# Two attention and expert layers: first weights split once and copied per tile by DMA, deeper gather rings

**Trace summary.** One profiled execution on the slowest core, in us unless ns is written; L12 is line 12 of the kernel. 1 busy time (PEld: TensorE's weight loads), 2 busy tenths in 40 slices (PEclk: granted clock), 3 DMA queues, 4 the chain that ended last, 5 costly groups with the idle time before them and its releaser, 6 DMA issues.

```text
span 1275.8 us, 29814 instructions
## 1 busy us (share of the span) xinstructions
PE 1049.0 (82%) x11227; PEld 811.5 (64%) x11227; DVE 821.1 (64%) x1982; ACT 656.4 (51%) x1206; POOL 765.7 (60%) x824
## 2 busy tenths in 40 slices
PE   4799999999889866899678889999888777997600
PEld 3567667667566656898665556666555566996600
DVE  5878887888898636355456777777775444554322
ACT  1467767767555444455354577776553343553200
POOL 1788888888667550565616776775342513665276
PEclk9899999999998959899897999999895587998855
DMA  9000000000000021232400000000000111332422
GB/s 248 1 3 2 11 2 11 11 2 10 4 9 10 2 65 32 59 82 74 63 22 22 20 16 23 24 24 14 1 10 9 40 48 40 77 77 67 63 68 80
DMA packets 56270, 46.01 MB, mean 36 GB/s; under 512 B 13570, under 2 KB 48258, under 8 KB 56130
## 3 DMA queue, kind: packets, MB, share of 16 engines
q0 software_dynamic: 9088, 18.63, 7.0%
q1 hardware_dynamic: 44690, 23.89, 6.6%
q10 hardware_dynamic: 2352, 1.58, 0.5%
HBM read 27.56 MB, written 16.52 MB: 35 GB/s over the span
## 4 chain that ended last, share of the span: by engine, by line
PE 56%; DVE 20%; POOL 7%; ACT 5%; issue 5%; DMA 4%; DVEq 1%; ACTq 1%; SPq 0%; POOLq 0%
PE PS L1924 7%; PE PS L1608 7%; PE PS L1701 5%; PE PS L1610 5%; PE PS L1762 5%; PE PS L1609 5%; POOL got L674 5%; PE PS L1683 3%; PE PS L1690 2%; DVE M L900 2%; DVE M L908 2%; PE PS L1742 2%; DMA xg<-normed,source 2%; PE PS L1666 1%; ACT minus L1498 1%
## 5 line engine op out<-in xcount | busy, mean ns | idle before, releaser
L1362 ACT ACTIVATE PT<-PS 128x768 f32<-128x768 f32 x256 | 206.9, 808 | 138.3 <-PE PS L1865 84.7
L560 POOL TENSOR_SCALAR_AFFINE_SELECT PT<-PT 128x512 f32<-128x512 f32 x256 | 179.2, 700 | 139.4 <-ACT PT L1362 138.8
L573 POOL DMA_INDIRECT xg<-normed,source x156 | 157.0, 1006 | 148.4 <-DVE source L1046 57.8
L1393 ACT ACTIVATE hid<-PS,b_cols 128x256 f32<-128x256 f32 x312 | 122.2, 474 | 110.1 <-PE PS L1610 109.4
L674 POOL DMA_INDIRECT got<-expert_rows,slot_of x128 | 123.1, 962 | 76.1 <-DMA expert_rows<-y_rows 29.1
L1924 PE MATMUL PS<-W,hid 128*128 x1248 | 159.9, 284 | 0.1
L1924 PEld LDWEIGHTS PS<-W,hid 128*128 128x128 f32 x1248 | 154.9, 201 | 0.5 <-issue 0.5
L1608 PE MATMUL PS<-xg_hi,w_hi 128*128 128x256 f32 x312 | 101.2, 324 | 33.3 <-DVE xg_lo L1111 33.3
L1701 PE MATMUL PS<-PT,v_aug 128*32 128x256 f32 (+1 forms) x2048 | 120.0, 356 | 1.9 <-POOL PT L560 1.9
L1683 PE MATMUL PS<-causal_b,ident_b 128*128 128x256 bf16 x512 | 105.6, 291 | 15.5 <-DVE q_aug L1207 14.9
L1610 PE MATMUL PS<-xg_lo,w_hi 128*128 128x256 f32 x312 | 94.2, 302 | 0.0
(11 more groups left out here) (302 smaller groups left out, 3122.9 us busy)
## 6 DMA issues: line engine op xcount, KB each, us to landing
expert_rows<-y_rows SPq DMA_DIRECT2D x78, 128.0 KB, 1.8
normed<-xn SPq DMA_DIRECT2D x16, 256.0 KB, 2.3
xg<-normed,source POOLq DMA_INDIRECT x156
W<-in_L_ffn_w_dram SPq DMA_DIRECT2D x1, 2048.0 KB, 13.8
got<-expert_rows,slot_of POOLq DMA_INDIRECT x128, 2.6
out_dram<-X SPq DMA_DIRECT2D x8, 256.0 KB, 2.5
b_rows<-in_L_ffn_b_dram SPq DMA_DIRECT2D x2, 512.0 KB, 3.5
C_prep<-const_dram ACTq DMA_DIRECT2D x1, 458.0 KB
```

The lines of the kernel that those rows point to most:

```text
L560: nc.gpsimd.affine_select(out=diagonals, in_=diagonals, pattern=[[0, 4], [1, P]], compare_op=ALU.is_ge, fill=0.0, base=0, channel_multipli ...
L573: nc.gpsimd.indirect_dma_start(out=xg[:, i % 4, b_, :], out_offset=None, in_=normed if i >= EARLY else normed[0:NH * P, :], in_offset=bass ...
L1362: s.activation(PT[:, unit % 2, pair, :, :, :], PS[:, 4:6, 0:3 * P].rearrange("p h (a q) -> p a h q", q=P), ACT.Exp).then_inc(m["exp_done"], 1)
L1393: ins = s.activation(hid[:, r % 2, k, :], h_bank[r % 2][k // 2][:, k % 2 * ROWS:(k % 2 + 1) * ROWS], ACT.Gelu, bias=b1_cols[:, bass.ds(e * ...
```

**Timings so far.**

| what | before |
|---|---|
| device time, median | 1279.75 us |
| profiled execution, its time / its span | 1277.65 us / 1275.8 us |
| busy: PE, DVE, ACT, POOL | 1049.0, 821.1, 656.4, 765.7 us |
| mean granted TensorE clock | 0.885 |
| chain that ended last: PE, DVE, POOL, ACT, DMA | 56%, 20%, 7%, 5%, 4% |
| first matmul of up-projection, stage 1 | 461.42 us |
| last matmul group L1924: stage 1 / stage 2 starts | 647.57 / 1205.94 us |
| two successive result gathers in the tail start | 1247.53, 1248.77 us |

**Task.**

```python
x = x + attn_a(layernorm(x), ...)      # x: 16 x 256 tokens of 128, 16 heads, causal
x = x + ffn(layernorm(x), ...)
x = x + attn_b(layernorm(x), ...)
x = x + ffn(layernorm(x), ...)         # the same expert weights again

def ffn(x):                            # E = 8 experts, D = 128, F = 512, TOP_K = 2
    flat = x.reshape(-1, D)            # T = 4096 tokens
    logits = flat @ gate_w + gate_b
    topv, topi = lax.top_k(logits, 2)
    topw = softmax(topv)
    for each expert e:
        h = gelu(flat @ W1e + b1e)     # approximate=False
        out += (h @ W2e + b2e) * routing weight of e
    return out
```

**Modification.** For each stage the first weights of all eight experts are split once, in four pieces of two experts, by ScalarE (high) and VectorE (low), before the first tile. For every tile SyncE's queue then copies the expert's high and low part, 256 KB each, from these two large buffers within the on-chip memory into rings of four. The row ring grows from four tiles to eight, the ring of results from 8 to 16 gathers, and a stage issues 24 result gathers instead of 16. Exp for the second half's weights moves from tile 0 to tile 37.

```diff
+AHEAD = 8
+BY_DMA = TILES
+RING = 4 * CT
-RESULTS_AT = FIRST_DONE + 5
-RESULTS = 4 * CT
-HIGH_BY_ACT = EARLY + 1
+RESULTS_AT = FIRST_DONE + AHEAD + 1
+ADDED_AT = FIRST_DONE + 5
+RESULTS = 6 * CT
...
+                def weights(i):
+
+                    if i == EARLY:
+                        sp.wait_ge(me["slots_ready"], 2)
+                    e = sp.value_load(expert_of[0:1, bass.ds(i, 1)], min_val=0, max_val=E - 1)
+                    for ring, every in ((w1_hi, every_hi), (w1_lo, every_lo)):
+                        sp.dma_start(ring[:, i % 4, :].bitcast(F32), every[:, bass.ds(e * F, F)].bitcast(F32)).then_inc(me[f"sent{i % 4}"], 16)
...
-                for c in range(NCH):
+                for c in range(NCH - 1):
                     keep(c, gate_norm_b(c))
+                sp.wait_ge(me["slots_ready"], 1)
+                sp.wait_ge(me["low"], E // 2)
+                for i in range(4):
+                    weights(i)
+                keep(NCH - 1, gate_norm_b(NCH - 1))
...
                 for i in range(TILES):
                     r = i % 4
+                    if i + 4 < BY_DMA:
+                        sp.wait_ge(me["up_ready"], i + 1)
+                        weights(i + 4)
                     sp.wait_ge(me["y_ready"], i + 1)
...
-                for i in range(4, TILES):
+                for i in range(AHEAD, TILES):
...
-                    pool.wait_ge(m["turned"], i - 3)
+                    pool.wait_ge(m["turned"], i - AHEAD + 1)
                     gather_rows(m, i)
...
+                    if i >= RESULTS_AT:
+                        gather_results(n, *results_at(i - RESULTS_AT))
+                for j in range(TILES - RESULTS_AT, RESULTS // 2):
+                    gather_results(n, *results_at(j))
...
+            def lows(m, k):
+
+
+                cols = slice(2 * k * F, 2 * (k + 1) * F)
+                dve.wait_ge(m["high"], k + 1)
+                v.tensor_tensor(every_lo[:, cols], W1[:, cols], every_hi[:, cols].bitcast(F32), ALU.subtract).then_inc(m["low"], 1)
...
+                    if s.kind == "turn":
+                        dve.wait_ge(experts_loaded, 32)
+                        lows(me, 0)
+                        lows(me, 1)
                     if s.kind == "out":
                         dve.wait_ge(m["freed_dve"], s.freed)
                         statistics(m, NCH - 1, 1 if n == "b" else 0)
-                        dve.wait_ge(experts_loaded, 32)
-                        for i in range(2):
-                            stage(me, i)
-                            split_rows(me, i)
+                        lows(me, 2)
+                        lows(me, 3)
+                        split_rows(me, 0)
+                        split_rows(me, 1)
...
+            def highs(m, k):
+
+                cols = slice(2 * k * F, 2 * (k + 1) * F)
+                s.activation(every_hi[:, cols], W1[:, cols], ACT.Copy).then_inc(m["high"], 1)
...
-                    if i == 0:
+                    if i == TILES - 2:
                         gap_exponent(n, 1)
```

More of the change, by code:

```diff
@@ L254, in gathers_at @@
     if c == 0:
-        return (2, range(2 * u, 2 * u + 2)) if u < 4 else (3, range(2 * u - 8, 2 * u - 6))
+        return (3, range(2 * u, 2 * u + 2)) if u < 4 else None
     return (c + 3, range(u, u + 1)) if c + 3 < NCH else None
@@ L262, in adds_at @@
     if c == 0:
-        return (2, range(2 * u - 2, 2 * u)) if 1 <= u < 5 else (3, range(2 * u - 10, 2 * u - 8)) if u else None
-    chunk, k = (c + 3, u - 2) if u >= 2 else (c + 2, u + 6)
-    return (chunk, range(k, k + 1)) if chunk < NCH else None
+        return (3, range(2 * u - 2, 2 * u)) if 1 <= u < 5 else None
+    return (c + 3, range(u - 2, u - 1)) if u >= 2 and c + 3 < NCH else (c + 2, range(u + 6, u + 7)) if u < 2 <= c < NCH - 2 else None
 def normal_at(unit):
@@ L272, in normal_at @@
     if c == 0:
-        return (2, norm_b(2), range(CT), 0) if u == 5 else None
+        return (2, norm_b(2), range(CT), 0) if u == 3 else None
     if u in (5, 6) and c + 2 < NCH:
@@ L285, in root_at @@
     if c == 0:
-        return (norm_b(2), 0) if u == 4 else None
+        return (norm_b(2), 0) if u == 2 else None
     if u == 3 and c + 2 < NCH:
@@ L295, in results_at @@
 def results_at(i):
-    k = 2 * (i - RESULTS_AT)
+    k = 2 * i
     return (k // (2 * CT), range(k % (2 * CT), k % (2 * CT) + 2)) if 0 <= k < RESULTS else None
@@ L375, in program @@
         source = sb("source", [P, BLOCKS], I32)
-        emap_f = sb("emap_f", [1, TILES, 3 * E])
         emap_s = sb("emap_s", [1, 4, TILES])
@@ L413, in program @@
         logit = sb("logit", [P, NT, E])
-        lane_hot = sb("lane_hot", [P, 2, P, NH], F16)
         block_hot = sb("block_hot", [P, 2, BLOCKS, NH], F16)
-        got = sb("got", [P, 2 * CT, D])
+        with ExitStack() as hot:
+            lane_hot = sb("lane_hot", [P, 2, P, NH], F16, hot)
+        got = sb("got", [P, RING, D])
+        emap_f = sb("emap_f", [1, TILES, 3 * E])
         with ExitStack() as att:
@@ L447, in program @@
         with ExitStack() as moe:
-            xg = sb("xg", [P, 4, RB, D], F32, moe)
+            xg = sb("xg", [P, AHEAD, RB, D], F32, moe)
             xg_hi = sb("xg_hi", [P, 2, ROWS], F32R, moe)
             xg_lo = sb("xg_lo", [P, 2, ROWS], F32R, moe)
-            w1_hi = sb("w1_hi", [P, 2, F], F32R, moe)
-            w1_lo = sb("w1_lo", [P, 2, F], F32R, moe)
             hid = sb("hid", [P, 2, FT, ROWS], F32, moe)
@@ L455, in program @@
             y_rows = sb("y_rows", [P, 4, RB, D], F32, moe)
+            sb("kept_free", [P, 800], F32, moe)
+            every_hi = sb("every_hi", [P, E * F], F32R, moe)
+            every_lo = sb("every_lo", [P, E * F], F32R, moe)
+            w1_hi = sb("w1_hi", [P, 4, F], F32R, moe)
+            w1_lo = sb("w1_lo", [P, 4, F], F32R, moe)
         PS = ctx.enter_context(nc.psum_tensor("PS", [P, 8, 512], F32))
@@ L484, in program @@
             "gap_ready", "exp_ready", "mask_ready", "rank_ready", "rank_copied", "hots_ready", "table_ready", "table_copied", "slots_ready",
-            "row0", "row1", "row2", "row3", "turned", "turned_hi", "split", "high", "staged", "up_ready", "gelu_ready",
+            "turned", "turned_hi", "split", "high", "low", "staged", *(f"sent{r}" for r in range(4)), "up_ready", "gelu_ready",
             "down_ready", "bias_ready", "y_ready", "stored0", "stored1", "stored2", "stored3",
-            *(f"got{k}" for k in range(2 * CT)), "got_used")} for n in "12"}
+            "got_used")} for n in "12"}
+        rows_landed = [sem(f"rows{r}") for r in range(AHEAD)]
+        got_landed = [sem(f"got{k}") for k in range(RING)]
         kept = {n: [sem(f"kept{h}_{n}") for h in range(2)] for n in "ab"}
@@ L573, in gather_rows @@
                     nc.gpsimd.indirect_dma_start(
-                        out=xg[:, i % 4, b_, :], out_offset=None, in_=normed if i >= EARLY else normed[0:NH * P, :],
-                        in_offset=bass.IndirectOffsetOnAxis(ap=source[:, k:k + 1], axis=0)).then_inc(m[f"row{i % 4}"], 16)
+                        out=xg[:, i % AHEAD, b_, :], out_offset=None, in_=normed if i >= EARLY else normed[0:NH * P, :],
+                        in_offset=bass.IndirectOffsetOnAxis(ap=source[:, k:k + 1], axis=0)).then_inc(rows_landed[i % AHEAD], 16)
             def first_rows(n, att):
@@ L583, in first_rows, with early_rows @@
                     gather_rows(m, i)
+            def early_rows(n):
+                for i in range(4, AHEAD):
+                    gather_rows(moe_sems[n], i)
             def attention_a():
@@ L634, in attention_a @@
                 root(m, gate_norm_b(NCH - 1))
+                early_rows("1")
             def attention_b():
@@ L664, in attention_b @@
                 root(m, gate_norm_b(NCH - 1), 1)
+                early_rows("2")
             def gather_results(n, c, rows=range(2 * CT)):
@@ L670, in gather_results @@
                     t, which = c * CT + k // 2, k % 2
-                    if c:
-                        pool.wait_ge(m["got_used"], 2 * CT * (c - 1) + k + 1)
+                    turn, at = divmod(c * 2 * CT + k, RING)
+                    if turn:
+                        pool.wait_ge(m["got_used"], (turn - 1) * RING + at + 1)
                     nc.gpsimd.indirect_dma_start(
-                        out=got[:, k, :], out_offset=None, in_=rows_out if c >= RESULTS // (2 * CT) else rows_out[0:FIRST_DONE * ROWS, :],
-                        in_offset=bass.IndirectOffsetOnAxis(ap=slot_of[:, which * NT + t:which * NT + t + 1], axis=0)).then_inc(m[f"got{k}"], 16)
+                        out=got[:, at, :], out_offset=None, in_=rows_out if c >= RESULTS // (2 * CT) else rows_out[0:FIRST_DONE * ROWS, :],
+                        in_offset=bass.IndirectOffsetOnAxis(ap=slot_of[:, which * NT + t:which * NT + t + 1], axis=0)).then_inc(got_landed[at], 16)
             def experts(n):
@@ L685, in experts @@
                         pool.wait_ge(kept[att][1], 16 * 4)
```

(80 more changed lines are left out.)

**Effect.** Change in run time: -5.0%.

The changed kernel takes 1214.76 us (median of four runs, 1213.09 to 1219.48) against 1277.26 us before (four runs; the 1279.75 us above was the median of the first three): ratio 0.9504, 95% interval 0.9443 to 0.9565, or 62.5 us less. It lies inside the predicted range; the point forecast was 14 us too high.

A forecast was written before the change was run, and what follows sets the result against it. TensorE's 3.43 us a tile was the floor, exceeded in early tiles by the weight chain and late by GpSimd's gathers. 2 x (13 + 14 - 5.5) + 10 + 3 = 56, less 7: 49 us, 1231, taken as 1229; range 1206 to 1258.

The forecast's parts named there:

- the gathers as the mechanism: Last 16 tiles of each stage: eight tiles of rows ahead let GpSimd fall behind without starving TensorE, 14 us a stage.
- The early tiles: First tiles of each stage, 5.14 us a tile against 3.43: 13 us a stage gained from weight copies and table change.
- the weight copies leaving the chain: First tiles of each stage: about 7 tiles x 1.7 us = 12 us a stage gained.
- the change of function tables: First tiles of each stage: the Gelu/Exp table change leaves the chain, 1 or 2 us more gained.
- The entry: Before each stage's first tile: the whole split and the first DMA must end first, costing 5.5 us a stage.
- Contention of the copies: Expert stages: 231 GB/s fills the DMA queues almost entirely, about 0.1 us a tile on some 70 tiles, 7 us lost.
- The strongest way to a slower kernel: Both stages: copies at weight-load rate make tiles 4.6 us or more, kernel about 1290 us; slower by over 1% given 0.05.
- The tail: After the last stage, where GpSimd sets the pace: 8 more results fetched inside the stage shorten it by 10 us.
- The attention's 3 us: Second attention: a lighter start gives 3 us.

**Why the prediction was right, and which terms were off.**

**The main cause is GpSimd's gathers in the last 16 tiles of each stage.** These tiles took 71.2 and 74.5 us before and 54.8 and 53.4 after, 37.5 of the 62.5 us gained. Two row and two result gathers take GpSimd 5 us, while TensorE needs 3.43 us a tile. With a ring (buffers used in turn) of four tiles of rows TensorE ran dry; with one of eight it did not. Putting back the row ring of four alone cost 30 us (1244.8 against 1214.8 us); putting back both rings, with 24 results still fetched inside a stage, cost 52.6 us (1267.4). With both rings deep and the weights split per tile again the kernel took 1221.7 us, 7 more than the changed one, so some 55 of the 62.5 us came without the copies of the weights.

The traces account for the last 16 tiles in two parts. Before, TensorE waited 11.7 and 15.1 us there for rows to land. And its granted clock averaged 0.95 and 0.89 against 1.00 after (1.00 is the level of 2.4 GHz, the means below it mix in times at 1.2 GHz), and its busy time was 58.2 and 59.2 us instead of 53.3 and 53.1. Together that is 16.6 and 21.1 us, and 16.4 and 21.1 were gained. In all eight traces of this case the clock was below 1.00 in just those of these stretches in which TensorE waited for rows. The forecast had no word of the clock.

The forecast named the gathers as the mechanism and gave it 28 us. The step that was too small took the first stage's 71 us for both stages, though the second had 74.5, and counted on 14 of the 16 us above 16 x 3.43. It also left out that GpSimd waited for VectorE's additions inside that stretch.

**The early tiles were mis-split, their sum was near.** The forecast gave 13 us a stage: 12 for the weight copies leaving the chain and 1 or 2 for the change of function tables. From the first tile's result to that of tile 22 the traces show 14.1 and 16.3 us less. Splitting the weights per tile again, with all else as in the changed kernel, gave back 9.1 and 11.5 of these, so the copies are worth 10 us there and not 12. For the table change there is little left: with Exp back at tile 0 in the changed kernel, the first five tiles took 19.1 us in both stages, against 19.4 and 19.0. Where ScalarE also copies weights there is not much room for it either: with the weights split per tile and Exp moved, these tiles took 25.9 and 27.1 us, against 27.0 and 27.5 in the kernel before. Most of the rest sits between tiles 5 and 6 (15.5 and 16.4 us before, 11.9 and 10.9 after, 12.1 and 12.2 with the weights split per tile), where TensorE makes the table that places the second half of the tokens in tiles. The forecast had no term of its own for it. In the trace before, its matmuls waited 3.55 us, in either stage, for the last pieces that VectorE makes for it (`block_hot`):

```profile
505.69 0.72 DVE block_hot L1016
506.44 0.82 DVE block_hot L1019
507.30 4.97 PE PS L1633 x32
```

In the trace after, VectorE had these done at 504.7 us and the table followed the second product of tile 5 with no idle time:

```profile
504.38 1.95 PE L1977 MATMUL PS<-W,hid 128*128 x16
506.17 4.95 PE L1682 MATMUL PS<-block_hot,lane_hot 128*128 128x78 f16 x32
```

The change had also moved the routing on VectorE one tile forward, and the kernel with the weights split per tile, which keeps that, shows no wait there either. That this accounts for the whole piece is argued from the traces; it wasn't undone alone.

**The entry costs more than forecast.** Splitting all eight experts and copying the first pair by DMA before the first tile was put at 5.5 us a stage; it measured 7.0 and 7.2 (from the attention's last output copy to the first tile's result 30.1 and 28.7 us before, 37.0 and 35.9 after). The forecast didn't say how much of its term was the hand-over from VectorE through the queue to TensorE; that hand-over alone takes 4.8 of the 7 us. Of the changed kernel, VectorE's last remainders, the first two copies on the queue of SyncE, and TensorE's first up-projection:

```profile
463.02 2.35 DVE L1151 TENSOR_TENSOR every_lo<-W,every_hi 128x1024 fp32r<-128x1024 f32 x2
```

```profile
466.39 0.57 SPq L541 DMA_DIRECT2D w_hi<-every_hi  x1
467.10 0.53 SPq L541 DMA_DIRECT2D w_lo<-every_lo  x1
```

```profile
470.21 0.55 PE L1657 MATMUL PS<-xg_hi,w_hi 128*128 128x256 f32 x1 [8.56 <-DMA w_lo<-every_lo]
```

From the end of the last remainder at 465.37 us to the first product 4.84 us pass, of which the first 1 us goes before the queue issues. In the kernel before, the first product started right behind VectorE's last instruction (461.42 us, and 461.37). The larger split itself costs less: counted from the attention's last output copy, VectorE was done after 15.3 us instead of 13.1.

**Contention of the copies was a false term.** The forecast scaled the share of 0.33 at 78 GB/s of the kernel before up to queues almost full at 231 GB/s, and took 7 us for it. The tiles kept their 3.43 us at 240 GB/s with a share of 0.78. The scale came from transfers in rows of 512 bytes, while a weight copy moves 2 KB per partition, so a byte may cost less of the queue; that this is the reason is argued, not tested. The strongest way to a slower kernel, copies at the rate of the weight load (2048 KB in 13.8 us) added to the rest, did not happen: the copies alone moved 153 GB/s (512 KB in 3.43 us) beside the gathers and stores. In the Trainium skill, "DMA: Bandwidth & Descriptors", section "Where 436 GB/s comes from", transfers within the on-chip memory are bound by the fabric at about 435 GB/s; the 240 GB/s here, part of them gathers and stores, agree as far as they go, and no run here came near the limit.

**The tail was right in size.** 8 more results fetched inside the last stage were put at 10 us. Fetching them after it again, with the second attention's order of work of before, lengthened the tail, which runs from the last tile's result to the end, from 59.4 to 69.5 us and the kernel from 1214.8 to 1224.7 us. Against the kernel before, whose tail took 67.6 us with as many gathers, it is 8.2 us shorter; where the 1.9 us between 67.6 and 69.5 come from stays open. (The 1.25 us a gather of the forecast is the distance between two starts; the row that it named has 0.96 us, the time that one keeps GpSimd busy.) The Trainium skill, "Perfetto Trace Analysis", section "DMA Instruction — SWDGE (GPSIMD)", says that such an instruction's interval ends with the making of descriptors, not with the data; the traces agree, 0.94 us on GpSimd for each gather and landings 2.7 us after issue, which overlap.

**The attention's 3 us can be seen at its start, not in its total.** The forecast gave 3 us to a second attention that begins with fewer result gathers. Its second output copy came 21.1 us after the first in the changed kernel, 25.7 in the kernel before and 27.9 with 16 results a stage again; part of that is only shifted, as the first copy came 2.5 us earlier before (43.6 against 46.1 us after the last tile). From the last tile of stage 1 to the last output copy of that attention it took 353.9 us before and 351.0 after, but five kernels with the lighter start took 350.2 to 354.5, and 16 results a stage 359.5. The granted clock of that stretch differs from trace to trace (0.87 before, 0.89 after, 0.85 with 16 results), so the total doesn't settle 3 us.

Summed, the forecast had 49 us net. The traces add 9.5 in the last tiles, 7 for the contention that didn't come and 4.4 in the early tiles, and take away 3.2 for the entry, 1.8 in the tail and 2 in the attentions: 63 us, the difference of the two spans. So the terms were off by 20.9 us one way and 7.0 the other. The range was wide enough for either; that the forecast came within 14 us is in part luck, as the errors partly cancelled.

**What to carry to other kernels.**

When one engine issues gathers of two kinds, compare its time per tile with the bottleneck's over the stretch in which both kinds run: a ring must be deep enough to hold the deficit of that stretch, here 1.6 us a tile over seven tiles with eight tiles ahead, and over eleven with four ahead and 24 results, as the fewer rows lie ready, the more are left to gather beside the results. Only four and eight tiles were run, so how few would do is open. Rings that feed each other in a circle have to be judged together, as the depth of one was worth nothing or 22.6 us according to the other. Work that is lifted out of a loop and put ahead of it can bring a first latency that nothing hides; here the longer start ate two thirds of what the loop gained (15.6 of 22.2 us).

**What the runs showed that was not expected.**

- The result ring of 16 against 8 is worth 22.6 us (1267.4 to 1244.8, from two series 2.5 us apart) with four tiles of rows ahead, and nothing that could be measured (1215.6 to 1214.8) with eight.
- 512 KB more a tile took the queues' share from 0.33 to 0.78 and did not lengthen a tile: 3.43 or 3.44 us before and after.
- Waiting cost TensorE twice: in the last 16 tiles of the second stage before it waited 15.1 us, and its granted clock of 0.89 instead of 1.00 cost another 6.0 us.
- The first attention, whose code no experiment altered up to its last output copy, ended between 442.3 and 462.1 us in the traces. Parts of the traces can be compared, to 1 or 2 us, where totals of single runs cannot.
